# Unused chunks of the first groups counted only, and five smaller placements moved, in a decoder layer on one core

### What is the reference?

```python
def attn(x):                       # 32 query heads, 8 key/value heads, head size 128, causal
    q, k, v = heads(x @ w_q), heads(x @ w_k), heads(x @ w_v)
    lq = x @ w_lq                  # 1024 -> 256, the latent queries
    lk, lv = heads(lq @ w_lk), heads(x @ w_lv)          # 32 heads each
    q, k, lk = rope(q), rope(k), rope(lk)
    a = causal_attn(q, repeat(k, 4), repeat(v, 4))
    l = causal_attn(q, lk, lv)
    return a @ w_o + l @ w_lo

x = layernorm(x + attn(x))
x = layernorm(x + fake_quant(x) @ fake_quant(ctx))      # integers 0..255 and a zero point
s_x, s_w = 448 / max|x|, 448 / max|w|                   # one scale for each whole tensor
x = layernorm(x + clip(x * s_x) @ clip(w * s_w) / (s_x * s_w))
```

### What was edited?

In the first group of each batch, the eight chunks 22 to 29 are no longer loaded or split: SP, ACT and POOL step their counters (ACT and POOL once by eight), and PE drains once and steps `chunk_used` by eight ahead of the attention units. One list of slots serves both batches. The maximum of the feed-forward weights over the partitions moves on POOL from chunk 6 of batch 1's first group to the end of batch 0's last group. The latent queries are accumulated in BANK_B in place of BANK_A, the last of their four chunks finishes one half before the other, and PE waits for each half where it is used. The last attention unit's `values` goes one output earlier in the tail. The first half of `ffn(1, ...)` goes ahead of two transposes. The last tile is measured, normalised and stored in halves.

```diff
--- before.py
+++ after.py
@@ -44,9 +44,8 @@
 LQ_POS, TAIL_POS = 8, 0
 
 
-FIRST_PARTS = [(0, 1), (2, 3), (4, 5), (6,), (7,), (8,), (), (9,), (), (10,), (), (11,), (12,), (13,), (14,), (15,)]
-
-NEXT_PARTS = [(0,), (1,), (2, 3), (4,), (5, 6), (7, 8), (), (9,), (), (10,), (), (11,), (12,), (13,), (14,), (15,)]
+FIRST_PARTS = [(), (), (), (), (), (8,), (), (9,), (), (10,), (), (11,), (12,), (13,), (14,), (15,)]
+
 CROSS_PARTS = {1: (0, 0), 2: (0, 1), 3: (1, 0), 4: (1, 1)}
 UNITS = 8
 ROPES = 2 * HG + 1
@@ -96,6 +95,11 @@
 
     pairs = UNITS // 2 * G + u // 2
     return 7 * pairs + ((5, 6, 7, 7)[i] if u % 2 else (1, 2, 4, 4)[i])
+
+
+def unused(g, c):
+
+    return isinstance(g, int) and g == 0 and C_PREV <= c < C_OWN
 
 
 def chunk(b, g, c):
@@ -302,6 +306,10 @@
                 if RAW_BACK[n]:
 
                     sp.wait_ge(lo_done, chunk(b, g, c) - RAW_BACK[n] + 1)
+                if unused(g, c):
+
+                    sp.sem_inc(raw_in[slot], 16)
+                    return
                 row = chunk(0, g, c)
                 sp.dma_start(w_raw[:, slot], wstream[row]).then_inc(raw_in[slot], 16)
 
@@ -411,16 +419,26 @@
                 sp.dma_start(q2[:, 2 * n:2 * n + 2].rearrange("p a (h n) -> p (a h) n", h=2),
                              q2_dram[2 * KT * b + 4 * n:2 * KT * b + 4 * n + 4].rearrange("h p n -> p h n")
                              ).then_inc(q2_in, 16)
-            for i in range(NT):
+            for i in range(NT - 1):
                 sp.wait_ge(y_done, i + 1)
                 sp.dma_start(out[i // TT, i % TT], tile(i)).then_inc(y_out, 16)
-            sp.wait_ge(y_out, 16 * NT)
+
+            for half in range(2):
+                part = slice(N * half, N * (half + 1))
+                sp.wait_ge(y_done, NT + half)
+                sp.dma_start(out[B - 1, TT - 1, :, part], tile(NT - 1)[:, part]).then_inc(y_out, 16)
+            sp.wait_ge(y_out, 16 * (NT + 1))
 
 
         @block.gpsimd
         def _(pool):
             def low(b, g, c, pos):
 
+                if unused(g, c):
+                    if c == C_PREV:
+                        pool.wait_ge(lo_done, chunk(b, g, c))
+                        pool.sem_inc(lo_done, C_OWN - C_PREV)
+                    return
                 pool.wait_ge(hi_done, chunk(b, g, c) + 1)
                 r, s = RAW_SLOT[pos], SPLIT_SLOT[pos]
                 nc.gpsimd.tensor_tensor(w_lo[:, s], w_raw[:, r], w_hi[:, s].bitcast(F32),
@@ -448,10 +466,6 @@
                 G = g + KVH * b
                 for c in range(CHUNKS):
                     low(b, g, c, c)
-                    if c == 6 and first and b:
-
-                        pool.wait_ge(w_run_done, 2 * KVH)
-                        nc.gpsimd.partition_all_reduce(col(W_ALL), col(W_RUN), P, RMAX).then_inc(w_all, 1)
                     if c == 12 and first:
                         wait(pool, colsum_ready, 2 * b)
                         nc.gpsimd.memset(col_part[:], 0.0).then_inc(cols_added, 1)
@@ -468,6 +482,10 @@
                 group(b, 0, True)
                 with pool.Fori(1, KVH) as g:
                     group(b, g, False)
+                if b == 0:
+
+                    pool.wait_ge(w_run_done, 2 * KVH)
+                    nc.gpsimd.partition_all_reduce(col(W_ALL), col(W_RUN), P, RMAX).then_inc(w_all, 1)
                 for c in range(C_TAIL):
                     low(b, KVH, c, TAIL_POS + c)
 
@@ -482,6 +500,11 @@
             def high(b, g, c, pos, n):
 
                 r, s = RAW_SLOT[pos], SPLIT_SLOT[pos]
+                if unused(g, c):
+                    if c == C_PREV:
+                        act.wait_ge(hi_done, chunk(b, g, c))
+                        act.sem_inc(hi_done, C_OWN - C_PREV)
+                    return
                 steps = g - n[0]
                 act.wait_ge(raw_in[r], 16 * (RAW_USE[n[1]] + steps * RAW_PER_GROUP[r]))
                 if SPLIT_BACK[n[1]]:
@@ -697,7 +720,7 @@
                         root_of_x1(b - 1, t)
                 for l in range(2):
                     act.wait_ge(*((chunk_used, chunk(b, 0, 0)) if l else (lq_ready, b + 1)))
-                    nc.scalar.activation(lq_hi[:, l], BANK_A[l][:], ACT.Copy).then_inc(lq_hi_done, 1)
+                    nc.scalar.activation(lq_hi[:, l], BANK_B[l][:], ACT.Copy).then_inc(lq_hi_done, 1)
                 group(b, 0, 0)
                 with act.Fori(1, KVH) as g:
                     group(b, g, 1)
@@ -1054,7 +1077,7 @@
                     dve.wait_ge(scalars, 1)
                 for l in range(2):
                     dve.wait_ge(lq_hi_done, 2 * b + l + 1)
-                    nc.vector.tensor_tensor(lq_lo[:, l], BANK_A[l][:], lq_hi[:, l].bitcast(F32),
+                    nc.vector.tensor_tensor(lq_lo[:, l], BANK_B[l][:], lq_hi[:, l].bitcast(F32),
                                             ALU.subtract).then_inc(lq_lo_done, 1)
                 if b == 0:
                     dve.wait_ge(consts_in, 64)
@@ -1139,8 +1162,9 @@
                     where = tile(i)[:, N * half:N * (half + 1)]
                     nc.vector.scalar_tensor_tensor(out=where, in0=BANK_A[2 * (i % 2) + half][:], scalar=col(INV),
                                                    in1=where, op0=ALU.mult, op1=ALU.add).then_inc(ffn_read, 1)
-                dve.wait_ge(ffn_read, 2 * (i - TT) + 2)
-                moments_of(i, NT + i)
+                    dve.wait_ge(ffn_read, 2 * (i - TT) + half + 1)
+                    link(nc.vector.bn_stats(stats[:, i, half], where))
+                nc.vector.bn_aggr(moments[:, i], stats[:, i].rearrange("p a n -> p (a n)")).then_inc(moments_ready, 1)
 
             b = B - 1
             p = 4 * KVH * (b + 1) - 2
@@ -1204,9 +1228,17 @@
             finish(TT)
             x2T_low(TT + 3)
             layernorm(TT, NT + TT, y_done)
-            for i in range(TT + 1, NT):
+            for i in range(TT + 1, NT - 1):
                 finish(i)
                 layernorm(i, NT + i, y_done)
+            i = NT - 1
+            finish(i)
+            dve.wait_ge(roots_ready, NT + i + 1)
+            link(nc.vector.reciprocal(spread[:, i:i + 1], spread[:, i:i + 1]))
+            for half in range(2):
+                where = tile(i)[:, N * half:N * (half + 1)]
+                nc.vector.tensor_scalar(where, where, moments[:, i, 0:1], spread[:, i:i + 1],
+                                        ALU.subtract, ALU.mult).then_inc(y_done, 1)
 
 
         @block.tensor
@@ -1311,11 +1343,6 @@
                     elif u == 3:
                         last.then_inc(part_ready, 1)
 
-            def skip(b, g, c):
-
-                split(b, g, c)
-                nc.tensor.drain().then_inc(chunk_used, 1)
-
             def column_sums(b):
 
                 pe.wait_ge(cols_added, (2 * KVH + 1) * (b + 1))
@@ -1355,6 +1382,8 @@
 
                 for l in range(2):
                     split(b, g, C_LK + l)
+                    if first:
+                        pe.wait_ge(lq_lo_done, 2 * b + l + 1)
                     for h in range(HG):
                         if l == 0 and not first:
 
@@ -1428,8 +1457,6 @@
 
                 def prev(i):
 
-                    if first:
-                        return skip(b, g, C_PREV + i)
                     if i == 0:
                         pe.wait_ge(o_lo_done, UNITS * G)
                     output(b, g, C_PREV + i, C_PREV + i, i, p, 4, queries_out)
@@ -1450,10 +1477,12 @@
                             transpose_q1(t)
                     if first and b and slot in CROSS_PARTS:
                         early_cross(*CROSS_PARTS[slot])
-                    for i in ((NEXT_PARTS if b else FIRST_PARTS)[slot] if first else (slot,)):
+                    for i in (FIRST_PARTS[slot] if first else (slot,)):
                         prev(i) if i < 8 else own(i - 8)
 
 
+                if first:
+                    nc.tensor.drain().then_inc(chunk_used, C_OWN - C_PREV)
                 part(0)
                 scores(G, 0)
                 part(1)
@@ -1477,22 +1506,16 @@
 
                 for c in range(C_LQ):
                     split(b, 0, c - C_LQ)
-                    for k in (2 * c, 2 * c + 1):
-                        if k % 2 == 0:
-
-                            pe.wait_ge(x_lo_done, 4 * b + k // 2 + 1)
-                        for l in range(2):
-                            if k == 0 and b:
-
-                                pe.wait_ge(added, 4 * (4 * KVH * b - 1) + l + 1)
-                            at = LAT * (k % 2) + P * l
-                            last = product(BANK_A[l][:], weights(LQ_POS + c, at, at + P), xk(k),
-                                           k == 0, k == KT - 1)
-                            if k == KT - 1 and l == 0:
-                                last.then_inc(lq_ready, 1)
+                    pe.wait_ge(x_lo_done, 4 * b + c + 1)
+
+                    pairs = [(k, l) for k in (2 * c, 2 * c + 1) for l in range(2)]
+                    for k, l in sorted(pairs, key=lambda a: a[1]) if c == C_LQ - 1 else pairs:
```

(9 more changed lines are left out.)

### What does the profiler show before the change?

How to read it: one execution, slowest core, us unless ns; L and a number is a source line. 1 busy time by engine, 2 the same in 40 slices (tenths; PEclk the granted TensorE clock), 3 DMA queues, 4 the chain that set the end, 5 groups by cost and what they waited for, 6 DMA issues and landing times.

```text
span 2512.0 us, 40346 instructions
## 1 busy us (share of the span) xinstructions
PE 2453.2 (98%) x12264; PEld 2067.0 (82%) x12264; DVE 1717.3 (68%) x3589; ACT 1132.0 (45%) x2576; POOL 923.3 (37%) x696
## 2 busy tenths in 40 slices
PE   7799999999999999999999999999999999999998
PEld 6688888888888888888767888888888888888877
DVE  5676667767676767666577676766767677667656
ACT  3443535344444435444365453544445353544550
POOL 4334242433334242433443425243342425334210
PEclk9999999999999999999999999999999999999999
DMA  5223231322323232323424323222232323234411
GB/s 172 93 80 97 60 106 53 98 64 70 94 76 96 61 101 61 87 68 99 129 86 133 105 70 110 69 86 77 84 104 71 106 73 106 61 93 144 155 34 67
DMA packets 124406, 226.24 MB, mean 90 GB/s; under 512 B 13088, under 2 KB 21408, under 8 KB 124192
## 3 DMA queue, kind: packets, MB, share of 16 engines
q1 hardware_dynamic: 119552, 216.91, 28.8%
q10 hardware_dynamic: 4768, 8.39, 1.0%
HBM read 206.37 MB, written 18.87 MB: 90 GB/s over the span
## 4 chain that ended last, share of the span: by engine, by line
PE 93%; DVE 2%; issue 1%; ACT 1%; DMA 1%; POOL 1%; SPq 0%; PEldq 0%; DVEq 0%; ACTq 0%; POOLq 0%
PE bank_a L1217 16%; PE bank_a L1218 16%; PE bank_a L1219 16%; PE bank_b L1217 13%; PE bank_b L1219 13%; PE bank_b L1218 13%; PE bank_b L1270 5%; DMA w_raw<-wstream 1%; PE bank_b L1539 1%; POOL w_lo L426 1%; DVE probs L821 0%; POOL acc L445 0%; PE bank_b L1406 0%; ACT w_hi L490 0%; PE bank_b L1522 0%
## 5 line engine op out<-in xcount | busy, mean ns | idle before, releaser
L426 POOL TENSOR_TENSOR w_lo<-w_raw,w_hi 128x512 fp32r<-128x512 f32 x632 | 845.0, 1346 | 1400.1 <-ACT w_hi L490 1380.4
L490 ACT ACTIVATE w_hi<-w_raw 128x512 fp32r<-128x512 f32 x632 | 392.7, 626 | 298.0 <-DMA w_raw<-wstream 115.3
L1217 PE MATMUL bank_a<-w_hi,o_hi 128*128 128x512 f32 x1024 | 410.2, 401 | 4.1 <-DVE o_lo L843 2.0
L1218 PE MATMUL bank_a<-w_lo,o_hi 128*128 128x512 f32 x1024 | 401.8, 392 | 0.0
L1219 PE MATMUL bank_a<-w_hi,o_lo 128*128 128x512 f32 x1024 | 401.6, 392 | 0.0
L527 ACT ACTIVATE probs<-probs,row_min 128x512 f32<-128x512 f32 (+3 forms) x512 | 281.6, 552 | 245.6 <-DVE row_min L821 243.1
L838 DVE TENSOR_TENSOR pT_lo<-bank_b,pT_hi 128x512 fp32r<-128x512 f32 (+1 forms) x384 | 207.2, 595 | 238.0 <-ACT pT_hi L533 238.0
L537 ACT ACTIVATE o_hi<-bank_b 128x512 fp32r<-128x512 f32 x128 | 76.8, 600 | 452.0 <-PE bank_b L1219 452.0
L832 DVE TENSOR_SCALAR probs<-probs,row_inv 128x512 f32<-128x512 f32 (+3 forms) x512 | 260.9, 569 | 4.5
L1217 PE MATMUL bank_a<-xT_hi,w_hi 128*128 128x512 f32 x544 | 215.7, 396 | 18.0 <-POOL w_lo L426 15.2
L1219 PEld LDWEIGHTS bank_a<-w_hi,o_lo 128*128 128x128 f32 x1024 | 192.6, 188 | 41.5
(11 more groups left out here) (168 smaller groups left out, 4686.5 us busy)
## 6 DMA issues: line engine op xcount, KB each, us to landing
w_raw<-wstream SPq DMA_DIRECT2D x632, 256.0 KB, 2.7
stage<-ctx SPq DMA_DIRECT2D x32, 256.0 KB, 2.8
stage_w<-wf SPq DMA_DIRECT2D x32, 256.0 KB, 2.8
q_scratch<-stage_q SPq DMA_DIRECT2D x32, 128.0 KB, 1.7
wf_hi_scratch<-piece_hi SPq DMA_DIRECT2D x16, 256.0 KB, 3.0
wf_lo_scratch<-stage_w SPq DMA_DIRECT2D x16, 256.0 KB, 3.4
wf_hi<-wf_hi_scratch SPq DMA_DIRECT2D x8, 512.0 KB, 7.6
wf_lo<-wf_lo_scratch SPq DMA_DIRECT2D x8, 512.0 KB, 8.1
```

The lines of the kernel that those rows point to most:

```text
L426: nc.gpsimd.tensor_tensor(w_lo[:, s], w_raw[:, r], w_hi[:, s].bitcast(F32), ALU.subtract).then_inc(lo_done, 1)
L490: nc.scalar.activation(w_hi[:, s], w_raw[:, r], ACT.Copy).then_inc(hi_done, 1)
L1217: nc.tensor.matmul(dst, still[0], move[0], start=start, stop=False)
L1218: nc.tensor.matmul(dst, still[0], move[1], start=False, stop=False)
```

### How fast was the old version?

| what | value |
| --- | --- |
| median of 3 runs | 2509.61 us (2509.36 to 2510.8) |
| the profiled execution: time, span | 2513.95 us, 2512.0 us |
| granted TensorE clock, mean | 0.995 |
| PE busy | 2453.2 us, 98% of the span |
| PEld busy | 2067.0 us, 82% |
| DVE busy | 1717.3 us, 68% |
| ACT busy | 1132.0 us, 45% |
| POOL busy | 923.3 us, 37% |
| chain that ended last | PE 93%, DVE 2%, issue, ACT, DMA and POOL 1% each |
| `w_hi` of one chunk on ACT (L490, 632 times) | 626 ns |
| `w_lo` of one chunk on POOL (L426, 632 times) | 1346 ns |
| a 512-column matmul in the chain | 0.23 us at the full clock, 0.43 us at half |

### What did the forecast say?

PE, busy 98% of the span, was taken as the bound, leaving only its 59 us idle and half-clock stretches to win. Terms 5 + 5 + 2 + 1 + 3 = 16 us, taken as 15, gave 2494.5 us, range 2487 to 2502.

### What happened to the run time?

Run time went down by 0.83%.

| | before | after |
| --- | --- | --- |
| median | 2510.2 us (2509.36 to 2513.61, 4 runs) | 2490.33 us (2488.39 to 2490.74, 4 runs) |
| ratio, 95% interval | | 0.9917 (0.9902 to 0.9933) |
| profiled span | 2512.0 us | 2488.9 us |
| PE busy / idle in the span | 2453.2 / 58.8 us | 2446.5 / 42.4 us |
| granted TensorE clock, mean | 0.995 | 0.997 |

By the ratio the kernel is about 20.8 us (0.83%) faster; the two medians are 19.9 us apart. Of the 23.1 us between the two profiled spans, 16.4 are idle time of PE and 6.7 are busy time of PE. The second part is clock: PE does the same 12264 matmuls, fewer of them at half clock.

A forecast was written before the change was run, and what follows sets the result against it.

The forecast's parts named there:

- The moved maximum: Border between the batches: PE's 3.4 us wait for a weight rest and about 1.7 us of half clock go; counted 5 us.
- The latent queries: Waits of 2.8 us for a bank and 1.4 us per batch for rests, 5.6 us in all; counted 5 us.
- The last values one output earlier: In the tail, saves the two waits of 1.0 us for `o_lo`; counted 2 us.
- The last tile in halves: At the end, one of two statistics (0.70 us) leaves the chain and the last store is half as long; 1 us.
- The unused chunks: 16 splits leave ACT and POOL, paying only where they delay the softmax; 3 us counted for both batches.
- Half of the feed-forward product ahead of two transposes: Gives nothing, since ACT still copies the first transpose before it centres the next tile.
- The way I named to be slower: ACT sits at the copy for 5.5 us, late cross attention inherits this, DVE catches other gains: 2515 us; slower 0.03.
- One new wait: One of the saved waits may pass to another engine, so 15 us was taken from the sum of 16.

### Why was the prediction right, and the term that it mis-sized?

I forecast 2494.5 us in a range of 2487 to 2502, faster, and 2490.3 us came. The main cause of the gain is that PE stands still for 16.4 us less (58.8 us before, 42.4 after in the profiled runs), mostly in the first group of each batch and at the border between the batches. Three parts of the change carry it: counting the unused chunks only (alone 9.5 us, interval 6.0 to 13.1), the latent queries' bank and half-wise waits (alone 6.8 us, 4.3 to 9.0) and the maximum moved on POOL (alone 4.8 us, 2.5 to 7.3). They add up to 21.1 us; the whole measured 20.8.

- The moved maximum, forecast 5 us: right in size, and in mechanism at the border. PE's wait of 3.5 us and the half clock after it went, 27.2 us of the same matmuls became 22.3, and POOL's absence of 14 us at the end of batch 0 cost PE no wait. About seven matmuls had run slow there, where I counted nine; they were worth 1.5 us. With this part alone PE's idle time later in the group grew by 1.1 us, and a half-clock stretch that did not come covered it.
- The latent queries, forecast 5 us of 5.6 us of waits: right in mechanism, somewhat small. The waits fell from 5.6 to 0.2 us. What I left out is that those in batch 1 were followed by a stretch at half clock, which went with them: 33.5 us became 27.3 there, and 1.2 us more came in batch 0.
- The last values one output earlier, forecast 2 us: wrong. The two waits of 1.0 us for `o_lo` are unchanged. They stand before the tail's first output, which needs the rest of the unit before last; `values` of the last unit comes after that output in either order, so moving it could not reach them. The step that failed is that I put the wait down to the moved call by the name of what it waits for, and did not ask which instruction waits.
- The last tile in halves, forecast 1 us: right. From the start of PE's last matmul to the end it takes 6.5 us, where the profiled kernels that keep the whole tile take 7.3, and one of the two statistics has left the chain.
- The unused chunks, forecast 3 us for both batches: this is the mis-sized term. It measured 9.5 us. I counted them only where they delay the softmax by POOL in batch 1, and gave batch 0 next to nothing. The step took "PE did no work for them" for "they cost PE little". With the chunks only counted, PE's idle time in the profiled run fell by 3.9 us in the first group of batch 0 (1.8 before the first scores, 2.1 in the units after) and by 2.1 in that of batch 1. In batch 0 they cost it by order: ACT, which serves the chunks and the latent values in one sequence, stood 2.1 us at a buffer for a chunk that no product reads, and PE waited 2.1 us for what stood behind it. With POOL's rests alone left out the kernel gave 6.0 us (3.5 to 8.3) and that wait stayed; with all eight only counted it fell to 0.3 us. In batch 1 the mechanism was the one I named: three rests stood between POOL's four corrections. Without them the corrections took 10.4 us instead of 14.0, PE's wait of 1.88 us for the softmax fell to 0.37, and 1.9 of the 2.1 us came with POOL's rests alone away. Beyond the idle time the profiled run had 17.1 us at half clock in place of 23.9 in these groups and at the border, about 3 us more that I had not counted; how much of that is chance stays open. PE's drains were not shown to matter: with them kept and the chunks counted, 6.5 us (3.8 to 9.3) came, and PE's idle time was no longer than with one drain.
- Half of the feed-forward product ahead of two transposes, forecast nothing: not contradicted. The wait of 2.2 us for the centred tile is in both orders, and putting the old order back gave a ratio of 0.9913 beside 0.9917, with intervals that overlap almost wholly. The way I named to be slower, ACT held at its copy, did occur, as ACT stands idle for 6.14 us there, but PE's wait did not grow by it.

So the missing 6.5 us of the unused chunks and 1.8 of the latent queries are partly set off by the 2 us for `o_lo` that did not come. That the forecast still lay within 4.2 us of the measured time is in part luck, as terms that were too small and one that did not come offset each other. One new wait appeared, as I allowed for: in the profiled run PE waits 1.8 us for the latent values' rests in batch 1.

What stays open is the share of the clock that is chance. PE's busy time fell by 6.7 us between the profiled runs, and in the first groups and at the border the time at half clock fell from 23.9 to 10.2 us. But two kernels that keep the old latent queries, with 3.1 and 3.3 us of waits there, ran that border in 30.8 and 31.3 us without half clock, where others took 33.1 to 33.5 with it. With the maximum moved alone, PE's wait of 1.70 us for the softmax in batch 1 had no half clock after it, where the 1.88 us of the kernel before had 6.83 us. And one stretch at half clock near the late cross attention shows in some profiled runs and not in others, whichever order the transposes have. The Trainium skill, "TensorE: Matmul & The Clock Gate", part 1, says that how many matmuls run cold varies from run to run, as the chip's window of observation does not start with the kernel. The runs agree: eight executions of one kernel, that with the chunks counted and the drains kept, had mean granted clocks of 0.995 to 0.997 and took 2498.0 to 2504.9 us. The profile of that kernel is of the fastest of them, and that of the counted chunks with one drain is of the slowest of its five, so the lengths of the two are not to be compared; their idle times can be.

### What carries over to other kernels?

Work whose result nobody reads is not free when in-order engines do it: look at what stands behind it in their order, above all where it waits for a buffer. Where the trace shows a half-clock stretch after a wait, add it to what the wait may give back, but with a chance below one: here such stretches came in some profiles and not in others with the same wait. Before counting a wait as saved, find the one instruction that waits, and ask whether the moved call comes before or after it.

### What did the runs show of the hardware?

- A reduction over the partitions on POOL is recorded as 0.38 us busy, but POOL does nothing else for 16.4 us (13.8 and 13.9 us at the new place): 6.4 to 6.6 us pass before the record and 7.0 to 9.4 us behind it. The page's busy time tells nothing of this; the gap in POOL's timeline does. Two `MODIFY_POOL_CONFIG` instructions stand at its start:

```profile
L454 POOLq MODIFY_POOL_CONFIG  x2: 11/11/11, 1214.7 to 1214.8; - x2
L454 POOL PARTITION_ALL_REDUCE sc<-sc x1: 378/378/378, 1221.2 to 1221.2; - x1
```

  The Trainium skill, "GPSIMD Engine Reference", section 1.1, says that such an instruction brings a library of code to the engine while the kernel runs. The rows show the instruction there; that the loading makes the 14 to 16 us no run here shows.
- The releaser that a profile names for a wait may be only the last of several that ended together, or not needed at all: 2.08 us put down to POOL were 2.08 us put down to DVE when POOL's instruction was gone.
